# Load order, PSUM ring width, weight centring and a transposed layout in a gated-attention and feed-forward kernel

### What does this kernel compute?

```python
# sublayer 1: pre-norm, gated linear attention with 16 heads of 64
n = (x - mean) / sqrt(var + eps)
q, k, v, a = n@Wq.T, n@Wk.T, n@Wv.T, sigmoid(n@Wg.T)      # split into heads
h = a_t[..., None] * h + k_t[..., None] * v_t[..., None, :]   # state, per token
y_t = einsum('bhd,bhde->bhe', q_t, h)
y = layernorm(y) * gamma + beta
x = x + y @ Wo.T
# sublayer 2: pre-norm, feed-forward with hidden 3072, int weights times 1/127
n = layernorm(x)
x = x + (silu(n @ w_gate.T) * (n @ w_up.T)) @ w_down.T
```

### What was edited?

The diff does the following. Row tiles 2 to 5 are queued by GpSimd between the two halves of the gate weights, no longer by SyncE. Until the first `A` step the ring has seven banks (the three, and those of `p_b` and `p_s`); from there it has three again, and the first attention steps wait for the borrowed banks. V of tile 2 moves ahead of `wo`, and Q and the rest of V behind it. The constant tiles for `wo` are made by GpSimd, early. Its last two results go to two `p_b` banks, and the 16 centring operations go two at a time, as steps `wm`, between the Q and V steps that follow. `s_x2T` is laid out by quarters of the tokens, so that its first half lies in the memory of Wg alone, and the transposes into that half are queued before the last group's K and wait for the last G instead. The store of the last output tile is split in two halves.

```diff
--- before.py
+++ after.py
@@ -104,17 +104,25 @@
     out += late[:1] + k0 + late[1:] + [("ec", 1)]
     out += [("KT", 0, 0), ("KT", 0, 1), ("KT", 1, 0), ("KT", 1, 1)]
     out += [u for u in p0 if u[0] == "V"]
-    rest = [u for u in p1 if u[0] == "K"] + [("KT", w, hf) for w in (2, 3) for hf in range(2)] + [u for u in p1 if u[0] in "QV"]
+    rest = [u for u in p1 if u[0] == "K"] + [("KT", w, hf) for w in (2, 3) for hf in range(2)]
+    rest += [("V", 2, 0), ("V", 2, 1), ("vs", 2)]
     out += [("A", 0)] + take(rest, 3) + [("ln1", 6), ("n1", 6)] + take(rest, 1) + [("A", 1)]
-    out += take(rest, 4) + [("ln1", 7), ("n1", 7)] + take(rest, 2) + [("wo",), ("xr", 2), ("xr", 3)]
-    out += take(rest, 4) + [("ln1", 8), ("n1", 8)] + take(rest, 4) + [("ln1", 9), ("n1", 9)] + rest + [("vs", 2)]
+    out += take(rest, 4) + [("ln1", 7), ("n1", 7)] + rest + [("wo",), ("xr", 2), ("xr", 3)]
+
+    rest = [u for u in p1 if u[0] in "QV" and u[:2] != ("V", 2)]
+    for j in range(8):
+        out += take(rest, 1) + [("wm", j)] + take(rest, j % 4 != 3)
+        if j in (2, 5):
+            w = 8 + j // 3
+            out += [("ln1", w), ("n1", w)]
+    out += rest
 
     early, late, last = hidden_order()
     for g in range(1, NG):
         if g + 1 < NG:
             queue = projections(g + 1)
             if g + 1 == NG - 1:
-                i = queue.index(("Q", NG - 1, 0))
+                i = queue.index(("K", NG - 1, 0))
                 for n in range(8):
                     queue.insert(i + 1 + 2 * n, ("x2t", n))
                 i = queue.index(("V", NW - 3, 0))
@@ -280,21 +288,29 @@
     a_xn, a_a2, a_m, a_ry = S("a_xn"), S("a_a2"), S("a_m"), S("a_ry")
 
     v_m, v_s1, v_k, v_q, v_ec = S("v_m"), S("v_s1"), S("v_k"), S("v_q"), S("v_ec")
-    v_wo, v_mask, v_add, v_h, v_y = S("v_wo"), S("v_mask"), S("v_add"), S("v_h"), S("v_y")
+    v_bw, v_wo, v_mask, v_add, v_h, v_y = S("v_bw"), S("v_wo"), S("v_mask"), S("v_add"), S("v_h"), S("v_y")
     v_xn, v_t, v_km = S("v_xn"), S("v_t"), S("v_km")
     v_ys, v_o, v_s2, v_hff, v_res = S("v_ys"), S("v_o"), S("v_s2"), S("v_hff"), S("v_res")
 
-    g_vs, g_xb = S("g_vs"), S("g_xb")
+    g_vs, g_xb, g_gb = S("g_vs"), S("g_xb"), S("g_gb")
 
     steps = order()
 
     RING = {"T": 1, "KT": 1, "G": 1, "L": 1, "V": 1, "K": 1, "Q": 1, "F": 1, "D": 1, "C": 2, "wo": 4}
+
+    p_ring = p_ring + p_b + p_s
     bank = {}
     n_ring = 0
+    n_banks = 7
     for st in steps:
+        if st == ("A", 0):
+            n_ring, n_banks = 0, 3
         for i in range(RING.get(st[0], 0)):
-            bank[(*st, i)] = n_ring % 3
-            n_ring += 1
+            if st[0] == "wo" and i >= 2:
+                bank[(*st, i)] = 1 + i
+            else:
+                bank[(*st, i)] = n_ring % n_banks
+                n_ring += 1
 
     f_at = {}
     for st in steps:
@@ -337,7 +353,7 @@
             e.wait_ge(x2t_in[i], 16 * 2)
 
     def tensor_program(t):
-        busy = [None, None, None]
+        busy = [None] * 7
 
         def ring(key):
 
@@ -426,7 +442,7 @@
                     busy[b] = (v_q, 8 * (g - 1) + p + 1)
             elif kind == "wo":
                 t.wait_ge(w_in["wo"], 16)
-                t.wait_ge(v_wo, 2)
+                t.wait_ge(g_gb, 2)
                 for i in range(4):
                     hf = i % 2
                     lhs = s_bb if i < 2 else s_gb
@@ -436,7 +452,7 @@
                                       s_wo[:, D * j + 512 * hf:D * j + 512 * (hf + 1)],
                                       start=(j == 0), stop=(j == 7))
                     mm.then_inc(pe_wo, 1)
-                    busy[b] = (v_wo, 3 + hf) if i < 2 else (v_wo, 4 + 8 * (hf + 1))
+                    busy[b] = (v_bw, i + 1) if i < 2 else (v_wo, 14 + i - 1)
             elif kind == "A":
                 w = st[1]
                 g, wl, r = group_of(w), place(w), w - 2
@@ -447,6 +463,8 @@
                         if r:
                             t.wait_ge(a_sq, 2 * (r - 1) + par + 1)
                             t.wait_ge(v_y, 2 * (r - 1) + par + 1)
+                        else:
+                            t.wait_ge(*busy[3 + par])
                         for h in range(16):
                             hp, p = h % 2, h // 2
                             rows = slice(64 * hp, 64 * (hp + 1))
@@ -464,6 +482,8 @@
                 for par in range(2):
                     if w:
                         t.wait_ge(v_add, 2 * (w - 1) + par + 1)
+                    elif busy[5 + par] is not None:
+                        t.wait_ge(*busy[5 + par])
                     rows = slice(C * par, C * (par + 1))
                     for h in range(16):
                         hp, p = h % 2, h // 2
@@ -507,7 +527,7 @@
                                   start=(j == 0), stop=(j == 7))
                 mm.then_inc(pe_ys, 1)
                 if r == 0:
-                    t.wait_ge(v_wo, 20)
+                    t.wait_ge(v_wo, 16)
                 for hf in range(2):
                     b = ring((*st, hf))
                     for j in range(8):
@@ -528,7 +548,7 @@
                 at_w = 0 if what == "g" else D
                 for j in range(8):
                     mm = t.matmul(p_ring[b][:], s_wgu[hc % 4][:, at_w + TILE * j:at_w + TILE * (j + 1)],
-                                  s_x2T[:, 2048 * j + 512 * t4:2048 * j + 512 * (t4 + 1)],
+                                  s_x2T[:, 4096 * t4 + 512 * j:4096 * t4 + 512 * (j + 1)],
                                   start=(j == 0), stop=(j == 7))
                 mm.then_inc(pe_f, 1)
                 busy[b] = (a_si, i + 1) if what == "g" else (v_hff, i + 1)
@@ -629,27 +649,19 @@
                                     buf[:, 512 * p:512 * p + n], ALU.mult).then_inc(v_q, 1)
                     own.saw(v_q)
             elif kind == "wo":
-                v.wait_ge(w_in["c"], 16 * 3)
-                v.wait_ge(v_xn, NS)
-                for j in range(8):
-                    ins = v.tensor_scalar(s_gb[:, TILE * j:TILE * (j + 1)], c_ones, s_gam[:, j:j + 1],
-                                          1.0 / D, ALU.mult, ALU.mult)
-                ins.then_inc(v_wo, 1)
-                for j in range(8):
-                    ins = v.tensor_scalar(s_bb[:, TILE * j:TILE * (j + 1)], c_ones, s_bet[:, j:j + 1],
-                                          None, ALU.mult)
-                ins.then_inc(v_wo, 1)
                 for hf in range(2):
-                    v.wait_ge(pe_wo, 1 + hf)
+                    v.wait_ge(pe_wo, hf + 1)
                     v.tensor_copy(s_bw[:, 512 * hf:512 * (hf + 1)],
-                                  p_ring[bank[(*st, hf)]][:]).then_inc(v_wo, 1)
+                                  p_ring[bank[(*st, hf)]][:]).then_inc(v_bw, 1)
+                    own.saw(v_bw)
+            elif kind == "wm":
+                j = st[1]
                 for hf in range(2):
                     v.wait_ge(pe_wo, 3 + hf)
-                    for j in range(8):
-                        part = s_wo[:, D * j + 512 * hf:D * j + 512 * (hf + 1)]
-                        v.scalar_tensor_tensor(part, part, s_gam[:, j:j + 1], p_ring[bank[(*st, 2 + hf)]][:],
-                                               ALU.mult, ALU.subtract).then_inc(v_wo, 1)
-                        own.saw(v_wo)
+                    part = s_wo[:, D * j + 512 * hf:D * j + 512 * (hf + 1)]
+                    v.scalar_tensor_tensor(part, part, s_gam[:, j:j + 1], p_ring[bank[("wo", 2 + hf)]][:],
+                                           ALU.mult, ALU.subtract).then_inc(v_wo, 1)
+                    own.saw(v_wo)
             elif kind == "A":
                 w = st[1]
                 g, wl, r = group_of(w), place(w), w - 2
@@ -860,8 +872,8 @@
                 in_=s_k[g % 2][:, 1024 * wl:1024 * (wl + 1)],
                 transpose=True).then_inc(kt_in[w % 2], 16)
 
-        for w in range(NS):
-            load_x(w)
+        load_x(0)
+        load_x(1)
         for st in steps:
             kind = st[0]
             if kind == "n1" and NS - 2 <= st[1] < NS:
@@ -905,15 +917,18 @@
                 else:
                     sy.wait_ge(pe_k, 8 * NG)
                     sy.dma_start(
-                        out=s_x2T[:].rearrange("p (j q c) -> p j q c", j=8, q=16)[:, :, r, :],
+                        out=s_x2T[:].rearrange("p (s j q c) -> p s j q c", s=4, j=8, q=4)[:, r // 4, :, r % 4, :],
                         in_=s_a2[w % 2][:].rearrange("p (j c) -> p j c", j=8),
                         transpose=True).then_inc(x2t_in[2 * (r // 4) + r % 2], 16)
             elif kind == "x2t":
                 r = st[1]
-                sy.wait_ge(pe_k, 8 * NG)
+                if r < 8:
+                    sy.wait_ge(pe_g, 2 * NW)
+                else:
+                    sy.wait_ge(pe_k, 8 * NG)
                 sy.wait_ge(a2_out[r % 2], 16 * (r // 2 + 1))
                 sy.dma_start(
-                    out=s_x2T[:].rearrange("p (j q c) -> p j q c", j=8, q=16)[:, :, r, :],
```

(24 more changed lines are left out.)

### Where does the old version spend its time?

How to read it: one execution, slowest core, us unless ns; L and a number is a source line. 1 busy time by engine, 2 the same in 40 slices (tenths; PEclk the granted TensorE clock), 3 DMA queues, 4 the chain that set the end, 5 groups by cost and what they waited for, 6 DMA issues and landing times.

```text
span 951.8 us, 16643 instructions; the slowest of 8 cores (946.2 to 951.8 us)
## 1 busy us (share of the span) xinstructions
PE 870.5 (91%) x6235; PEld 421.9 (44%) x6336; DVE 342.4 (36%) x603; ACT 264.3 (28%) x483; POOL 123.2 (13%) x118
## 2 busy tenths in 40 slices
PE   0688669999999999989999999999999999999998
PEld 0345224454455445544444444444444444444443
DVE  3514663376557636546622221122222211111111
ACT  1362114833663472245641111111111110000000
POOL 3000010031111112233112111111110000000000
PEclk9999879999999999999999999999999999999999
DMA  9994412344553424996239666465524002223222
GB/s 226 165 168 72 111 33 46 92 110 101 110 106 120 90 56 104 155 157 120 68 90 141 80 78 78 59 74 61 62 23 45 1 1 87 91 91 112 107 89 89
DMA packets 117390, 87.31 MB, mean 92 GB/s; under 512 B 96064, under 2 KB 98368, under 8 KB 117312
## 3 DMA queue, kind: packets, MB, share of 16 engines
q0 software_dynamic: 59712, 29.60, 25.5%
q1 hardware_dynamic: 57600, 56.63, 23.2%
HBM read 85.40 MB, written 19.40 MB: 110 GB/s over the span
## 4 chain that ended last, share of the span: by engine, by line
PE 79%; DMA 6%; issue 5%; DVE 4%; ACT 4%; POOL 1%; ACTq 0%; DVEq 0%; SPq 0%; POOLq 0%
PE p_r L530 31%; PE p_r L542 17%; PE p_r L418 11%; PE p_r L405 6%; PE p_r L383 5%; PE p_r L514 4%; DMA s_wgu<-wui 3%; DMA s_wg<-wgT 2%; ACT s_e L768 1%; DVE s_wo L650 1%; PE p_b L455 1%; ACT s_q L813 1%; PE p_r L435 1%; PE p_s L470 1%; ACT s_k L817 1%
## 5 line engine op out<-in xcount | busy, mean ns | idle before, releaser
L530 PE MATMUL p_r<-s_x2T,s_wgu 128*128 128x512 bf16 x1497 | 330.6, 379 | 9.3 <-DMA s_wgu<-wui 5.8
L530 PEld LDWEIGHTS p_r<-s_x2T,s_wgu 128*128 128x128 bf16 x1536 | 149.4, 98 | 186.7 <-issue 7.8
L542 PE MATMUL p_r<-s_wd,s_hff 128*128 128x512 bf16 x752 | 165.1, 379 | 2.0 <-DVE s_hff L723 1.1
L723 DVE SCALAR_TENSOR_TENSOR s_hff<-p_r,s_act 128x512 bf16<-128x512 f32 x96 | 66.4, 692 | 249.9 <-PE p_r L530 239.6
L844 ACT ACTIVATE s_act<-p_r 128x512 f32<-128x512 f32 x96 | 57.2, 597 | 246.4 <-PE p_r L530 246.3
L542 PEld LDWEIGHTS p_r<-s_wd,s_hff 128*128 128x128 bf16 x768 | 75.1, 98 | 92.0 <-issue 1.6
L383 PE MATMUL p_r<-s_wg,s_xT 128*128 128x512 bf16 x279 | 69.3, 398 | 25.8 <-DMA s_wg<-wgT 14.0
L981 POOL TENSOR_TENSOR s_xr<-s_xr,s_bw 128x1024 f32<-128x1024 f32 x16 | 34.0, 2125 | 348.8 <-DMA s_xr<-xs 332.3
L731 DVE TENSOR_TENSOR s_x<-p_r,s_x 128x512 f32<-128x512 f32 x32 | 22.1, 692 | 144.9 <-PE p_r L542 144.9
L405 PE MATMUL p_r<-s_wv,s_xT 128*128 128x512 bf16 x280 | 65.5, 391 | 7.5 <-DVE s_wo L650 4.9
L418 PE MATMUL p_r<-s_xT,s_wk 128*128 128x512 bf16 (+1 forms) x312 | 63.0, 357 | 1.4 <-issue 1.1
(11 more groups left out here) (81 smaller groups left out, 688.7 us busy)
## 6 DMA issues: line engine op xcount, KB each, us to landing
s_xr<-xs SPq DMA_DIRECT2D x18, 512.0 KB, 6.5
x2d<-s_xr SPq DMA_DIRECT2D x16, 512.0 KB, 4.8
s_x<-x2d SPq DMA_DIRECT2D x16, 512.0 KB, 3.2
out<-s_x SPq DMA_DIRECT2D x16, 512.0 KB, 2.6
s_x<-xs SPq DMA_DIRECT2D x14, 512.0 KB, 5.5
s_wgu<-wgi POOLq DMA_DIRECT2D x24, 256.0 KB, 6.9
s_wgu<-wui POOLq DMA_DIRECT2D x24, 256.0 KB, 7.9
s_wd<-wdi POOLq DMA_DIRECT2D x8, 768.0 KB, 11.2
```

Source lines behind the costliest of these rows:

```text
L530: mm = t.matmul(p_ring[b][:], s_wgu[hc % 4][:, at_w + TILE * j:at_w + TILE * (j + 1)], s_x2T[:, 2048 * j + 512 * t4:2048 * j + 512 * (t4 + ...
L542: mm = t.matmul(p_ring[b][:], s_hff[hc][:, TILE * ts:TILE * (ts + 1)], s_wd[:, D * hc + 512 * hf:D * hc + 512 * (hf + 1)], start=(hc == 0) ...
L723: v.scalar_tensor_tensor(s_hff[hc][:, 512 * t4:512 * (t4 + 1)], p_ring[bank[(*st, 0)]][:], SCL * SCL, s_act[i % 2][:], ALU.mult, ALU.mult) ...
```

### How long did it take before?

| | |
|---|---|
| time, median of 3 runs | 952.65 us (952.27 to 955.19) |
| the profiled execution | 953.36 us, span of its slowest core 951.8 us |
| spans of the 8 cores | 946.2 to 951.8 us |
| granted TensorE clock, mean of a core | 0.986 to 0.991 |
| busy: TensorE, VectorE, ScalarE, GpSimd | 870.5, 342.4, 264.3, 123.2 us |
| TensorE's share of the chain that ended last | 79% |

### What was predicted before the run?

TensorE, nearly always busy behind 127 us, carries earlier gains to the end whole; ahead of that no engine is full and the three-bank ring holds the first stage. 18 + 12 + 1 = 31 us, so about 922 us, range 911 to 935.

### Did it help?

New time over old: 0.9696, so faster.

The changed kernel takes 924.77 us (median of 4 runs, 922.74 to 925.8) against 953.19 us before (median of 4): a ratio of 0.9696, 95% interval 0.9672 to 0.9721, or 28 us. Now and then an execution of a kernel shows one die at a lower granted clock and takes 7% longer or more; every time given for a kernel here is a median without such executions. In the profiled execution the changed kernel's cores have spans of 915.5 to 924.3 us and granted clocks of 0.990 to 0.996.

A forecast was written before the change was run, and what follows sets the result against it.

The forecast's parts named there:

- the first stage: Up to the first V product: load order and seven banks start V at 61 us instead of 79, a gain of 18 us.
- the Wo step: TensorE's waits for constant tiles (5.1 us) and centring-held banks (4.9, 3.7) go: 14 us, VectorE may give 2 back.
- the end: The earlier transposes and the split last store are worth 1 us together at most.
- Gate weights: Start of the first stage: four row tiles moved behind the first weight half, so G starts near 15 us instead of 25.
- TensorE's own pace: Gate products before V: with seven banks G runs through TensorE's 41 us of busy time, 15 + 41 = 56 us.
- the arrival of the V weights: Before V: weights issued around 8 us take 51.8 us to land, so V can't start before 60 us; 61 taken.
- the way to the other side: Late rows 2 to 5 delay VectorE's norms; Q and centring collide on VectorE: 956 us; chance of slower 0.03.

### Why was the prediction right, and where a step of it failed?

The prediction was 922 us in a range of 911 to 935, with 18 us from the first stage (up to the first V product), 12 from the Wo step and 1 from the end. Measured: 924.77 us, with 12.2, 14.6 and 0.7 us in the traces. The first two terms missed by 5.8 us one way and 2.6 us the other, so the sum, 31 us against 28, owes part of its closeness to luck.

**The main cause.** Two gains of like size, one after the other, both ahead of 130 us, and then kept to the end because TensorE is nearly always busy there (766 of the 794 us behind it). About 14 us come from the Wo step: with it alone put back the kernel took 938.6 us, and TensorE waited 13.6 us again for constants and for banks held by VectorE's centring. About 13 us come from the first stage, half from the load order (with the row tiles put back on SyncE the kernel took 931.74 us) and half from the ring (with three banks 930.52 us). With both put back it took 938.5 us. The losses of the two parts, 13.7 and 13.8 us, come to 27.5 us, and the gain is 28.4.

**Gate weights: right.** The forecast was a start of the gate products near 15 us instead of 25, by moving four row tiles behind the first half of the weights. It was 15.8. The same megabytes move in nearly the same time (the V weights land at 59.9 us, before at 58.3); only the order changed. This agrees with the Trainium skill, "DMA: Bandwidth & Descriptors", section "Issuing engines are not separate DMA queues": transfers of SyncE and GpSimd run on the same 16 engines and interleave. Here the first gate half took 22.5 us beside six row tiles of SyncE and 13.4 us beside two.

**Mis-sized: the first stage.** The prediction held the three-bank ring, with each gate product waiting for ScalarE, to be what keeps TensorE from being full there. It let seven banks run the stage "at TensorE's own pace", 15 us plus the 41 us that TensorE was busy, and named the arrival of the V weights, 60 us, as what would then hold V. V started at 68 us, 8 us behind its weights. TensorE spent 41.6 us busy between the first gate product and V, as counted, but 52.2 us passed, against 55.3 before. So of the 12.2 us gained up to V, 9.1 are the earlier start and only 3.1 come from less waiting. Between these two points the waits for ScalarE to free a bank, 8.1 us before, went; those for VectorE, which the prediction left out, rose from 4.9 to 10.5 us. No bank removes them: each tile's transposes wait for VectorE's norm (2.7 us), and its gate product for VectorE's copies of those transposes (7.2 us).

Part of it the change brought itself, a mild form of what the prediction had named as the way to the other side: rows that come late and hold up VectorE's norms. VectorE works off its program in the order written, and the statistics of tile 2 stand there ahead of the norm of tile 1. In the changed kernel's chain of waits tile 2 lands at 18.4 us, and the norm of tile 1, whose rows lay ready at 8 us, comes behind its statistics:

```profile
3.12 15.28 DMA s_xr<-xs
...
20.38 0.82 DVE s_xn L603
```

TensorE stood 2.2 us for it. With the row tiles back on SyncE the way from the first gate product to V took 48.9 us, 3.3 us less: 1.7 us less waiting, and 1.6 us less busy time, at a granted clock of 0.93 against 0.87. So the ring alone had shortened this way by 6.4 us, from 55.3, and the load order gave 3.3 of its 9.6 us back, about half to waits and half to the clock; no run changes the order of the statistics alone.

From 18 to 45 us, where these waits lie, the granted clock was 0.75. Idle products set into them raised it to 0.94 and brought V forward by 2.7 us, to 65.3; of the 10.5 us of waits for VectorE 8.4 stayed. The Trainium skill, "TensorE: Matmul & The Clock Gate", section "What's actually happening", says that the throttled state is the default and activity releases it; the trace agrees, 0.75 without the added products and 0.94 with them.

**The Wo step: right mechanism, a little larger.** Forecast: 14 us of waits go and VectorE gives 2 back. Nothing was given back: in the stretch of Q and V with the centring spread between the evictions, 107 to 130 us, TensorE was busy for 23.1 of 23.3 us. A wait can also cost more than its length, when products behind it run at the lower clock level: with the centring in one block TensorE waited 5.6 us and the kernel lost 7.9, the next 40 matmuls taking 10.87 us instead of 8.63. For the whole step that is not shown: the waits of 13.7 us were worth 14.6 us between the traces, and 13.8 us by the kernel with the step alone put back. Spreading the centring made about half of that; by the order of the steps it needs the borrowed banks, since results kept in the three-bank ring would block the Q products that stand between; the spreading without those banks wasn't tried.

**The end: right.** 0.7 us were gained behind the first scores, where 1 us at most was forecast; the cores of one execution differ by more. SyncE's wait for the last store fell from 2.2 to 1.7 us, so the split store can account for most of it; the earlier transposes weren't tried alone.

### What carries over to other kernels?

A stage in which no engine is full isn't yet a stage that a deeper ring will fill: list the waits of the engine that you expect to become full, and subtract only those whose releaser the change removes. The round trips to another engine stay, and a wait that is taken away can come back under another releaser: here 8.1 us for banks went and 5.6 us for VectorE came. Order transfers by first use, and then look at who, in program order, waits for the one that was put back: an early statistic of a late tile held up an early tile. Long blocks of work on the engine that evicts are best cut up and put between evictions, with their operands in buffers that the evictions don't need.

### What did the runs show of the hardware?

A gap of 5.6 us on TensorE cost about 8 us, because matmuls behind it ran at the lower of the two clock levels (1.2 against 2.4 GHz) for a while: 40 of them took 10.87 us instead of 8.63, and the granted clock from 107 us to the scores was 0.88 instead of 1.00. Eight matmuls of a gate product took 3.57 us at the lower level and 1.89 at the higher. Products that do nothing, set into gaps of 1 to 4 us, raised the granted clock between 18 and 45 us from 0.75 to 0.94, and the first gate product started no later, at 15.77 us against 15.83.
